# The running sum y kept in memory instead of on chip, in an attention and mixture-of-experts kernel

## The diff under test

The tile y is gone from the chip. In `route_and_share` the tile of x is loaded to a staging tile, the shared expert's result is added to it there, and it is stored to the output. In `experts` ScalarE copies each half of an expert's result out of PSUM to a staging tile, and GpSimd issues one transfer per step (a step later) that adds the staging tile, 128 x 2 x 512 f32, to the output in memory; each waits until the one before it has landed. In `project_out` VectorE adds only the bias, and the transfers to the output accumulate too, each after the one before. Regions of y that served as raw space for weights in the first two stages get tiles of their own.

```diff
@@ route_and_share, sync
+                def store_y(t, s):
+                    wait_first(sp, passed, added, t + 1)
+                    sp.dma_start(g["out"][:, :, tokens(t)], y_st[s][:]).then_inc(y_stored, 16)
...
                 def tile(t, s, first):
                     if not first:
+                        wait_first(sp, passed, y_stored, 16 * t)
+                        load_y(t, s)
                         keep(t - 1, 1 - s)
-                        wait_first(sp, passed, added, t)
-                        if not (isinstance(t, int) and t == B - 1):
-                            load_y(t + 1, 1 - s)
+                        store_y(t - 1, 1 - s)
@@ experts, vector: step
-                def add(n, t, c):
-                    dve.wait_ge(out_done, 2 * n + c + 1)
-                    v = g["y"][:, c, t * TT:(t + 1) * TT]
-                    nc.vector.tensor_tensor(v, out_ps[:], v, ALU.add).then_inc(added, 1)
...
-                    if not first:
-                        add(n - 1, before, 0)
                     dve.wait_ge(gated, 2 * n + 2)
...
                     attend("LR")
-                    if not first:
-                        add(n - 1, before, 1)
                     attend("O1")
@@ experts, scalar: step
+                def take_out(n, s, c):
+                    act.wait_ge(out_done, 2 * n + c + 1)
+                    if c == 0:
+                        reached(act, summed, 16 * (n - 1))
+                    nc.scalar.activation(y_st[s][:, c], out_ps[:], ACT.Copy).then_inc(taken, 1)
...
                     nc.scalar.activation(h[1][0:IR], gu_ps[2][0:IR], ACT.Tanh, scale=0.5).then_inc(gated, 1)
+                    if not first:
+                        take_out(n - 1, 1 - t % 2, 0)
                     attend("O0")
                     attend("LR")
                     if not (last and t == B - 1):
                         round_low(n + 1)
                     attend("O1")
+                    if not first:
+                        take_out(n - 1, 1 - t % 2, 1)
@@ experts, gpsimd: step
+                def sum_out(n, t):
+                    wait_first(pool, passed, taken, 2 * n + 2)
+                    if not (isinstance(n, int) and n == 0):
+                        wait_first(pool, passed, summed, 16 * n)
+                    pool.dma_start(g["out"][:, :, t * TT:(t + 1) * TT], y_st[t % 2][:], accum_op=ALU.add).then_inc(summed, 16)
...
                         rest_h(n - 1)
+                        if not (is_first(e) and t == 1):
+                            sum_out(n - 2, (t - 2) % B)
@@ experts, tensor
                 def out(n, ws, m):
-                    reached(pe, added, 2 * n + m)
+                    reached(pe, taken, 2 * n + m)
@@ project_out
-                        pool.dma_start(g["out"].rearrange("(c p) t -> p c t", p=P)[:, :, tok], g["y"][:, :, tok]).then_inc(stored, 16)
+                        if t > 2:
+                            pool.wait_ge(stored, 16 * (t - 2))
+                        pool.dma_start(g["out"][:, :, tok], y_st[t % 2][:], accum_op=ALU.add).then_inc(stored, 16)
...
+                    if t >= 2:
+                        dve.wait_ge(stored, 16 * (t - 1))
                     for c in range(KC):
-                        v = g["y"][:, c, t * TT:(t + 1) * TT]
-                        nc.vector.scalar_tensor_tensor(v, out_ps[s][:, c], g["bias"][:, GW + c:GW + c + 1], v, ALU.add, ALU.add).then_inc(added, 1)
+                        nc.vector.tensor_scalar(y_st[s][:, c], out_ps[s][:, c], g["bias"][:, GW + c:GW + c + 1], None, ALU.add).then_inc(added, 1)
```

More of the change, by code:

```diff
@@ L127, in project @@
         rstd = [sb(f"rstd{s}", [P, BLK], F32) for s in range(2)]
-        pw, causal = g["y"][:, 0, 0:PW], g["y"][:, 1, 0:TT]
+        pw, causal = sb("pw", [P, PW], F32)[:], sb("causal", [P, TT], F32)[:]
         pw_hi, pw_lo = sb("pw_hi", [P, PW], F32R), sb("pw_lo", [P, PW], F32R)
@@ L456, in route_and_share @@
         tokens = lambda t: ds(t * TT, TT)
+        y_st = [sb(f"y_shared{s}", [P, KC, TT], F32) for s in range(2)]
+        y_stored = sem("y_stored")
         with nc.Block() as block:
@@ L459, in _ @@
             def _(sp):
+                def store_y(t, s):
+                    wait_first(sp, passed, added, t + 1)
+                    sp.dma_start(g["out"][:, :, tokens(t)], y_st[s][:]).then_inc(y_stored, 16)
                 def load_y(t, s):
-                    sp.dma_start(g["y"][:, :, tokens(t)], a["x_t"].rearrange("(c p) t -> p c t", p=P)[:, :, tokens(t)]).then_inc(y_in[s], 16)
+                    sp.dma_start(y_st[s][:], a["x_t"].rearrange("(c p) t -> p c t", p=P)[:, :, tokens(t)]).then_inc(y_in[s], 16)
                 def keep(t, s):
@@ L476, in _ @@
                 sp.dma_start(inv_i[:], a["inv"].to_broadcast([E, E])).then_inc(inv_in, 16)
+                sp.sem_inc(y_stored, 16)
                 load_y(0, 0)
-                load_y(1, 1)
                 for q in range(2):
@@ L487, in tile @@
                     if not first:
+                        wait_first(sp, passed, y_stored, 16 * t)
+                        load_y(t, s)
                         keep(t - 1, 1 - s)
-                        wait_first(sp, passed, added, t)
-                        if not (isinstance(t, int) and t == B - 1):
-                            load_y(t + 1, 1 - s)
+                        store_y(t - 1, 1 - s)
                 tiles(sp, tile)
                 keep(B - 1, 1)
+                store_y(B - 1, 1)
+                sp.wait_ge(y_stored, 16 * B + 16)
                 for s in range(2):
@@ L576, in add @@
                     dve.wait_ge(y_in[s], count)
-                    v = g["y"][:, :, tokens(t)]
+                    v = y_st[s][:]
                     nc.vector.tensor_tensor(v, out_ps[:], v, ALU.add).then_inc(added, 1)
@@ L813, in experts @@
         low2_done, weighted2, low2_rounded, low2_ready = map(sem, "low2_done weighted2 low2_rounded low2_ready".split())
-        out_done, added = sem("expert_out_done"), sem("expert_added")
+        out_done, taken, summed = sem("expert_out_done"), sem("expert_taken"), sem("expert_summed")
+        y_st = [sb(f"y_part{s}", [P, KC, TT], F32) for s in range(2)]
         WXS = lambda c, m: slice((c * 4 + m) * P, (c * 4 + m + 1) * P)
@@ L1081, in step @@
                     quad = 4 * e + q
-                    before = (t - 1) % B
                     ahead = not (last and q == NQ - 1)
@@ L1145, in _ @@
                 weight2(last_step, 1)
-                add(last_step, B - 1, 0)
-                add(last_step, B - 1, 1)
                 copy_y(NQUAD - 1, last_step)
@@ L1246, in _ @@
                 round_low2(last_step)
+                for c in range(KC):
+                    take_out(last_step, 1, c)
             @block.gpsimd
@@ L1327, in _ @@
                 rest_h(last_step)
+                sum_out(last_step - 1, B - 2)
+                sum_out(last_step, B - 1)
+                pool.wait_ge(summed, 16 * (last_step + 1))
             @block.tensor
@@ L1497, in project_out @@
         wo_rounded, wo_split = sem("wo_rounded"), sem("wo_split")
+        y_st = [sb(f"y_last{s}", [P, KC, TT], F32) for s in range(2)]
         sums = sb("last_sums", [P, N_SUMS], F32)
@@ L1593, in build @@
 def build(nc, a, out):
-    g = {"out": out}
+    g = {"out": out.rearrange("(c p) t -> p c t", p=P)}
     scratch = lambda n, s, d: nc.dram_tensor(n, s, d, kind="Internal").ap()
@@ L1606, in build @@
         sb = lambda n, s, d: ctx.enter_context(nc.sbuf_tensor(n, s, d))
-        for n, s, d in (("y", [P, KC, T], F32), ("x_hi", [P, KC, T], F32R), ("x_lo", [P, KC, T], F32R), ("bias", [P, GW + KC], F32),
+        for n, s, d in (("x_hi", [P, KC, T], F32R), ("x_lo", [P, KC, T], F32R), ("bias", [P, GW + KC], F32),
                         ("ident_bf", [P, P], BF16), ("causal_bf", [P, TT], BF16), ("cat_sign", [P, 1], F32)):
@@ L1624, in build @@
                 g[n] = sba(n, s, d)
-            g["shared"] = g["y"][:, 0, PW:PW + SG + SD]
+            g["shared"] = sba("shared", [P, SG + SD], F32)[:]
             g["consts"] = [(g[n][:], a[n]) for n in ("bias", "cat_sign", "entry")]
```

## The computation

```python
xn = _layernorm(x)                                   # x: (8, 512, 256)
out = x + attention(xn) + ffn(xn)

def attention(xn):                                   # 16 heads of 16, causal
    q, k, v = xn @ Wq + bq, xn @ Wk + bk, xn @ Wv + bv
    return softmax(q @ k.T * scale + causal) @ v @ Wo + bo

def ffn(xn):                                         # 8 experts, all computed
    w = top-6 of softmax(xn @ gate_weight.T), per expert: soft, scalar
    y = sum over f of scalar[f] * expert(f, xn, soft[f])
    return y + silu(xn @ sh_gate.T) * (xn @ sh_up.T) @ sh_down.T
```

## The kernel as it stood

| | |
|---|---|
| time, median of 3 | 1515.79 us (1515.3 to 1517.21) |
| the profiled execution: time, span | 1515.03 us, 1513.3 us |
| PE (TensorE) busy | 1332.3 us, 88% |
| DVE (VectorE) busy | 1007.5 us, 67% |
| ACT (ScalarE) busy | 706.4 us, 47% |
| POOL (GpSimd) busy | 734.5 us, 49% |
| adds of the experts' halves to y, DVE L1027 | 128, 88.1 us, mean 688 ns |
| exponentials of 128x512, ACT L1199 | 256, 152.7 us, mean 596 ns |
| DMA queues: hardware, software | 143.80 MB, 32.2%; 4.19 MB, 0.7% of 16 engines |
| transfers, issue to landing, where the page has it | 2.1 to 3.9 us |

### Its profile

The page is one execution under the profiler, slowest core; times in us unless marked ns, Lnnn a source line. Parts: engine busy times, 40 slices in busy tenths (PEclk is TensorE's granted clock), DMA queues, the critical chain, the costliest instruction groups (busy, mean ns, idle before and its releaser), DMA issues. The chain is left out here.

```text
span 1513.3 us, 25349 instructions
## 1 busy us (share of the span) xinstructions
PE 1332.3 (88%) x6528; PEld 890.0 (59%) x6528; DVE 1007.5 (67%) x2360; ACT 706.4 (47%) x1186; POOL 734.5 (49%) x774
## 2 busy tenths in 40 slices
PE   6886999588999999999999999989999999999855
PEld 4664777255566656566566655555666566665533
DVE  6876778556766776677667766666777667676433
ACT  3555445244444545455454554444445455544411
POOL 1334222246555556565455556555555565555524
PEclk9998999699999999999999999999999999999977
DMA  5776222223223333232332333223332232222235
GB/s 178 214 201 191 64 64 77 78 73 92 81 72 96 104 81 86 88 98 82 88 89 80 90 101 91 80 74 90 103 88 72 90 101 86 79 83 62 70 115 200
DMA packets 106987, 149.56 MB, mean 99 GB/s; under 512 B 17441, under 2 KB 55457, under 8 KB 105697
## 3 DMA queue, kind: packets, MB, share of 16 engines
q1 hardware_dynamic: 105696, 143.80, 32.2%
q0 software_dynamic: 1152, 4.19, 0.7%
HBM read 109.40 MB, written 38.14 MB: 97 GB/s over the span
## 5 line engine op out<-in xcount | busy, mean ns | idle before, releaser
L1304 POOL TENSOR_TENSOR h<-h,scalar_rep 128x512 f32<-128x512 f32 (+1 forms) x128 | 165.1, 1290 | 469.8 <-DVE h L1116 415.7
L1199 ACT ACTIVATE prob<-score_ps 128x512 f32<-128x512 f32 x256 | 152.7, 596 | 426.9 <-PE score_ps L1397 425.3
L1057 DVE CUSTOM_DVE_ANT_0 max_ps<-max_ps,causal_bf 128x128 f32<-128x128 f32 (+3 forms) x411 | 209.7, 510 | 125.0 <-PE max_ps L1382 119.1
L84 PE MATMUL expert_gu<-x_hi,expert_w 128*128 128x512 f32 x384 | 191.0, 498 | 7.1 <-issue 7.1
L1382 PE MATMUL max_ps<-k_stack,q_stack 96*128 96x128 bf16 (+3 forms) x411 | 132.1, 321 | 65.6 <-DVE row_max L1057 62.4
L1264 POOL TENSOR_TENSOR eh_lo<-h,eh_hi 128x512 fp32r<-128x512 f32 (+1 forms) x128 | 161.2, 1280 | 15.5 <-ACT eh_hi L1155 12.5
L85 PE MATMUL expert_gu<-x_lo,expert_w 128*128 128x512 f32 x384 | 154.9, 403 | 0.0
L1382 PEld LDWEIGHTS max_ps<-k_stack,q_stack 96*128 96x128 bf16 x411 | 40.3, 98 | 193.8 <-DVE row_max L1057 122.1
L86 PE MATMUL expert_gu<-x_hi,expert_w 128*128 128x512 f32 x384 | 154.2, 402 | 0.0
L1397 PE MATMUL score_ps<-q_stack,k_stack 99*128 99x512 bf16 (+3 forms) x512 | 123.6, 302 | 4.7 <-ACT prob L1202 2.8
L84 PE MATMUL expert_out<-eh_hi,expert_w 128*128 128x512 f32 x256 | 110.6, 432 | 2.9 <-DVE eh_lo L1022 1.5
(11 more groups left out here) (193 smaller groups left out, 3200.1 us busy)
## 6 DMA issues: line engine op xcount, KB each, us to landing
soft_rep<-sw_scr SPq DMA_DIRECT2D x128, 128.0 KB
scalar_rep<-sw_scr SPq DMA_DIRECT2D x64, 256.0 KB, 3.6
qk_scr<-qk_split SPq DMA_DIRECT2D x64, 192.0 KB, 2.7
v_scr<-v_tok SPq DMA_DIRECT2D x8, 1024.0 KB, 3.9
v_stack<-v_scr SPq DMA_DIRECT2D x32, 256.0 KB, 3.2
y_scr<-low SPq DMA_DIRECT2D x32, 256.0 KB, 2.1
q_stack<-qk_scr SPq DMA_DIRECT2D x64, 96.0 KB
k_stack<-qk_scr SPq DMA_DIRECT2D x64, 96.0 KB
```

The source lines that it names most:

```text
L84: nc.tensor.matmul(out, w_hi, x_hi, start=start, stop=False)
L1057: nc.vector.tensor_tensor_reduce(out=bank[:, 0:wd], in0=bank[:, 0:wd], in1=g["causal_bf"][:, TT - wd:TT], scale=1.0, scalar=NEG, op0=ALU.a ...
L1199: nc.scalar.activation(o, s_ps[:], ACT.Exp, scale=SCALE).then_inc(exped, 1)
L1304: nc.gpsimd.tensor_tensor(h[c][rows], h[c][rows], srep[rows], ALU.mult).then_inc(scaled, 1)
```

## On the chip

Slower: a run takes 3.3% more time than it did.

The changed kernel takes 1569.3 us (median of 4, 1563.22 to 1571.6), the kernel before 1516.5 us (median of 4, 1515.3 to 1520.76). The ratio is 1.0328 with a 95% interval of 1.0304 to 1.0352: slower by about 53 us, where 27 us faster was forecast. The traces are of one execution of each kernel; their spans, 1513.3 and 1569.9 us, are 56.6 us apart.

The account below looks back on a forecast made before the run. TensorE was taken to set the expert stage's pace, waiting mostly for VectorE's row maxima. From 1516 us, less 37 and 8 for waits, plus 10 for ScalarE and 8 for draining and last-stage waits: 1489 us, range 1466 to 1514.

Parts of the forecast that it names:

- TensorE sets the pace: Expert stage: TensorE busy 1105.10 of 1200 us; what it still waits for is mostly VectorE's row maxima, 62.4 us in 49 waits.
- nearly all of the 1.18 us, 37 us in all: Odd steps' ends, expert stage: without the second add the cast probably precedes GpSimd's subtraction, saving TensorE's wait, 37 us.
- 31 times: Expert stage: how often nearly all of TensorE's 1.18 us wait at an odd step's end was to go, 37 us.
- 8 us more come from the smaller waits: Expert stage: the smaller TensorE waits at the other row maxima give perhaps 8 us, of 25 us.
- ScalarE's delay of 10 us: Expert stage: ScalarE's second copy delays the next step's first exponential, costing about 10 us over 64 steps.
- The draining and the waits in the last stage, 8 us,: Expert stage's end and last stage: draining accumulating transfers and waiting for each costs about 8 us, from landings of 2 to 4 us.
- Other transfers have room: Whole kernel: transfers other than the accumulating ones have room; no cost was put in the sum.
- The strongest way to the other side: Expert stage: 64 accumulating transfers hold up small loads or GpSimd by 0.7 us a step, giving 1534 us; slower had 0.13.

## Afterwards

### Why the prediction was wrong

**The main cause.** Of the two traces' 56.6 us the expert stage makes 33.6 us and the last stage 23 us.

In the expert stage, by the time that each of an expert's eight steps takes, one for each tile of tokens, step 5 is 2.6 us longer (19.55 us instead of 16.92 us), eight times: 21 us. GpSimd's issue of the transfer, 1.19 us, stands ahead of its masks there and moves them into VectorE's split of a weight; with the transfers left out, or their issue moved to later in the step, step 5 took 17.3 us. The step of tile 0 is 1.6 us longer (20.16 us instead of 18.58 us), 13 us in all: with the adds gone two of VectorE's four small operations on the row maxima are held by GpSimd's subtractions there instead of one; with VectorE given useless adds again, and no transfers, it took 18.42 us. Step 4 adds 6 us; VectorE's waits for a small load fall there (10.8 of 12.6 us). Step 7 adds 3 us; tiles 2 and 6 gave 8 us back. At the long waits TensorE's granted clock fell to half, 85 us of the stage instead of 49 us, and that makes its own matmuls 12.7 us slower, a part of the 33.6 us; the other 20 us are waits.

The sides of the change don't add up: ScalarE's copies without VectorE's adds and without any transfer put the last expert matmul at 1472.9 us instead of 1446.9 us (26 us); ScalarE's copies with useless adds back on VectorE, still without transfers, put it at 1473.2 us (26 us, at another tile); the transfers with VectorE doing copies in place of its adds put it at 1476.2 us (29 us); the whole change 1480.5 us.

The last stage is longer mainly because its transfers accumulate: made plain, with all waits kept, it took 70.9 us instead of 89.4 us, and plain without waits 65.8 us, against 66.4 us before. With accumulating transfers and no waits between them it took 82.3 us, and with the waits but no transfers in the expert stage to drain 81.8 us; each of the two is worth some 7 us.

**That TensorE sets the pace and waits mostly for VectorE's row maxima** was right, and stayed right: 56.1 us of waits in the stage before, 73.7 us after.

**That taking the adds away lets the cast, a small VectorE operation on the row maxima that a GpSimd subtraction held, run ahead of GpSimd, and so saves nearly all of the 1.18 us, 37 us in all:** this is the step that failed. Nothing of the 37 us came: VectorE splits the row maxima into parts by four small operations, 32 times in the kernel, and TensorE's waits behind these splits were 45.4 us before and 46.1 us after, and the four small operations together took 58.5 us instead of 60.0 us. The cast is the third of four dependent operations, and GpSimd does not one subtraction there but two in a row, so with the add gone the chain met them at other moments and not at none. At the very place that I had read, the same step of the same expert, the cast was still held, for 1.15 us by the second subtraction, and TensorE waited 1.05 us instead of 1.18 us. It was held at 20 of 32 places, before at 26. At tile 0 the cast took 0.17 us in four of seven steps, but the second operation was held 1.15 us and the fourth 1.18 us (in the other three the first and the third), and TensorE's waits of 1.15 us became 1.86 to 2.18 us. Only at tile 2 did the chain get through free, in seven of eight steps, and there TensorE's wait fell from 2.58 to 2.18 us, by 0.4 us, though the cast took 1.0 us less. GpSimd's second subtraction stood in the same trace, at 802.60 us, right behind the first; I took in only the one that the cast met, and moved only the cast. "31 times" was also more than the trace had: 26 splits had the cast held, and the wait of 1.18 us wasn't the same at all of them.

**That 8 us more come from the smaller waits:** they did shrink where looked at (the way from the low-rank matmul to the wait behind the split is 0.2 us shorter in tiles 0, 2 and 6, some 5 us over 24 steps). At tile 0 that was lost again at the next maximum; at tile 2 it was kept.

**ScalarE's delay of 10 us** went the right way and was larger than what was found there: exponentials in steps 5 and 7 hold TensorE 0.4 to 0.5 us longer, 14 times, and its waits for them went from 2.8 to 8.6 us, 5.8 us more. I didn't see that the same copy delays a weight's rounding and, with it, VectorE: with useless adds in VectorE's program and no transfers, VectorE waited 1.02 us instead of 0.39 us for that rounding at tile 2, and the step took 23.66 us instead of 20.77 us.

**The draining and the waits in the last stage, 8 us,** were a term much too small: 23 us. I took the landings of plain transfers (2 to 4 us) for accumulating ones. In the last stage of the changed kernel they are on the chain of waits:

```profile
1509.07 9.02 DMA out_t<-y_last
...
1528.15 9.04 DMA out_t<-y_last
...
1537.73 5.89 DMA out_t<-y_last
...
1556.71 5.82 DMA out_t<-y_last
```

Each tile costs one transfer from issue to landing, 5.7 to 9.0 us, and 0.5 us more until the next is issued: 9.5 us for each of the first three, 6.3 to 6.4 us for the other four. The kernel before needed 6.54 us a tile, set by other loads, and its last three stores followed each other in 4.9 us.

**"Other transfers have room"** was wrong: VectorE waited 12.6 us for a small load that it had not waited for, 2.4 us when the transfers were plain, 1.4 us when the expert stage had none, 52.4 us when they were issued later in the step. And GpSimd had long waits, but not at the place where the issue stood: it held back the masks, and with them VectorE's weight split (24.5 us instead of 17.5 us).

**The strongest way to the other side** named a right suspect, the transfers, at 0.7 us a step; by themselves they cost 29 us, 0.45 us a step. I gave it too little of a chance. The loss that needs no transfer, 26 us, wasn't among the ways I named, and the clock was in no term.

What stays open: how the waits and the clock would share the loss if one of them were taken away. The 12.7 us are what the slower matmuls took, but no run kept the waits and left the clock at full. And no kernel undid the collisions at tile 0 and in step 5 at once.

### What to carry to other kernels

Work taken off an engine is worth what its next reader stops waiting for, and that isn't the duration of the work where two engines hold each other up: follow the whole dependent chain to its end at its new place in time, with everything the other engine does in that stretch, not the one operation that was held before. Here two useless adds of 0.69 us in each step made three of eight tiles 1.2 to 1.7 us faster each, and a fourth 3.9 us slower, so that the stage stayed as long as it was. An accumulating transfer isn't a plain one with a sum for free: per 512 KB it took 3.5 us of all 16 engines instead of 1.4 us and 1.19 us of GpSimd instead of 0.75 us, so measure one before you put it on a chain.

### What was not expected of the hardware

- The accumulating transfer of 512 KB: 272 packets instead of 144, 3.5 us of 16 engines instead of 1.4 us, landing after 5.8 us instead of 3.4 us (8.2 us beside other loads). These are worked out from 19584 and 10368 packets, and 16.3% and 6.4% of the span, over 72 transfers.
- A VectorE operation of 0.17 us took up to 1.32 us when a GpSimd subtraction was under way: its own size played no part in these traces, only GpSimd's end. One that began 0.01 us after the subtraction did still took 0.17 us.
- TensorE's clock fell behind waits of 1.88 us (tile 0) and 2.21 us (tile 5) to matmuls of 0.63 to 0.80 us, and didn't behind the waits of 1.16 us and 1.23 us at the same places before. Such a wait cost more than its length. It didn't fall each time: behind the longer waits of tile 2 (2.58 us before, 2.18 us after) it fell in six of eight steps of either kernel.
